# A transformer decoder block on one core: other waits in the first stage, another order at the two ends of cross attention

## The edit

Six things change.

- **Loads of the first normalisation.** Its scale and bias get a semaphore of their own, `w_norm`; ACT waits for those two before it scales half 0 and for the other six (`w_in`) only before it splits the context's weights. TensorE waits for no load.
- **Order on DVE at the start.** Five small memsets move behind the moments of half 0; the token subtractions of half 0 move ahead of the last group of weights and of the normalisation of half 1.
- **POOL in stage A.** Before it subtracts the tokens of half n + 1, POOL waits until DVE has normalised half n + 2 (`nx_ready`).
- **XA's weights.** The split of `wco` goes from DVE, between C and XA, to POOL, in SA's twelfth window (`ahead_c`, step -30).
- **XA's opening.** The first score goes to bank 4, which nothing in C's last steps still needs; the scores in banks 0 and 1 wait for the low parts that they need, one by one. The waits for all low parts of C and for all maxima go. The early tiles start one place earlier (half 3) and the last is no longer behind C's last product.
- **XA's close.** In the last two windows the sums over values for the second half of the queries go to bank 6, so they need not wait until bank 5 is turned out; scores then go round four banks instead of five.

```diff
-                    sp.dma_start(lns_sb[:, i, :], s.rearrange("(k p) -> p k", p=P)).then_inc(w_in, 16)
+                    sp.dma_start(lns_sb[:, i, :], s.rearrange("(k p) -> p k", p=P)).then_inc(w_in if i else w_norm, 16)
...
-            pe.wait_ge(w_in, 16 * 8)
             pe.wait_ge(consts_ok, 1)
...
-            act.wait_ge(w_in, 16 * 8)
+            act.wait_ge(w_norm, 16 * 2)
             act.wait_ge(ones_ok, 7)
             scaled(A, 0, 0, 0, 0)
             for k in range(KC):
                 tokens_high(0, 0, k)
+            act.wait_ge(w_in, 16 * 6)
...
             moments_a(0, 0)
+            ones_and_spare()
             heads_low(0)
             normalize(A, xt, 0, 0)
+            heads_low(1)
             moments_a(0, 1)
-            for c in range(1, 3):
-                heads_low(c)
-            normalize(A, xt, 1, 1)
             for k in range(KC):
                 tokens_low(0, 0, k)
+            heads_low(2)
+            normalize(A, xt, 1, 1)
...
                     if more:
                         deviation(A, 2 * (b + 1) + hf, hf)
+                        pool.wait_ge(A.nx_ready, 2 * (b + 1) + hf + 1)
                     for k in range(KC):
...
-        EARLY_X = {4: (1, 3), 5: (0, 1, 3), 6: (0, 2, 3), 7: (0, 1, 2, 3)}
+        EARLY_X = {3: (3,), 4: (1, 3), 5: (1, 3), 6: (0, 1, 2, 3), 7: (0, 1, 2)}
...
-        XA = Attention("X", False, LX, 2, qx_parts, kx_parts, vx_aug, cross_ctx, [0, 1, 4], [5], [(2, 3), (6, 7)],
+        XA = Attention("X", False, LX, 2, qx_parts, kx_parts, vx_aug, cross_ctx, [4, 0, 1], [5], [(2, 3), (6, 7)],
...
+        END_RING = {SA: 5, XA: 4}
...
-            return [y, *(a.s_banks[(use - at + c) % a.SB] for c in range(a.SB)), x][at % 5]
+            return [y, *(a.s_banks[(use - at + c) % a.SB] for c in range(a.SB)), x][at % END_RING[a]]
+
+        def acc_bank(a, v, hf):
+            return a.m_banks[1][0] if a is XA and v >= 4 * B - 2 and hf else a.acc[hf % a.AB]
+
+        def acc_free_for(a, v, hf):
+            n = 2 * v + hf
+            return 2 + n - a.AB + 1 - (a is XA and n > 2 * (4 * B - 2))
...
                     pe.wait_ge(a.exp_done, score_free(a, use))
+                    if a is XA and use in (1, 2):
+
+                        pe.wait_ge(C.lo_ready, 2 * 2 * B + use)
...
-                pe.wait_ge(a.m_free, 2 * a.MT + 1)
                 sequence(pe, a, slot)
...
-            pe.wait_ge(C.lo_ready, 2 + 2 * 2 * B)
             pe.wait_ge(SA.acc_free, 2 + 2 * 4 * B)
...
-            weights_split(wco_sb, wco_hi, wco_lo, 1)
...
+                if step == -30:
+                    pool.wait_ge(w_late, 16 * 4)
+                    pool.tensor_copy(wco_hi[:, :, :], wco_sb[:, :, :]).then_inc(wco_high, 1)
+                    pool.wait_ge(wco_high, 1)
+                    pool.tensor_tensor(wco_lo[:, :, :], wco_sb[:, :, :], wco_hi[:, :, :].bitcast(F32), ALU.subtract
+                                       ).then_inc(wco_low, 1)
```

More of the change, by code:

```diff
@@ L324, in score_bank @@
             x, y = a.m_banks[1]
-            return [y, *(a.s_banks[(use - at + c) % a.SB] for c in range(a.SB)), x][at % 5]
+            return [y, *(a.s_banks[(use - at + c) % a.SB] for c in range(a.SB)), x][at % END_RING[a]]
[4 more added lines that the diff above has]
+            return 2 + n - a.AB + 1 - (a is XA and n > 2 * (4 * B - 2))
         def score_free(a, use):
             at = use - 4 * a.NS * (4 * B - 2)
-            return a.SB + use + 1 - (a.SB if at < 0 else 4 if at < 5 else 5)
+            return a.SB + use + 1 - (a.SB if at < 0 else 4 if at < 5 else END_RING[a])
         LAG = 2
@@ L822, in scores @@
                     pe.wait_ge(a.exp_done, score_free(a, use))
+                    if a is XA and use in (1, 2):
+                        pe.wait_ge(C.lo_ready, 2 * 2 * B + use)
                     if use == 4 * a.NS * (4 * B - 2):
                         pe.wait_ge(a.m_free, (a.MT + 1) * 4 * B - 1)
-                    if use == 4 * a.NS * (4 * B - 2) + 4:
+                    if a is SA and use == 4 * a.NS * (4 * B - 2) + 4:
                         pe.wait_ge(a.m_free, (a.MT + 1) * 4 * B)
@@ L837, in weigh @@
                     if kb == 0:
-                        pe.wait_ge(a.acc_free, 2 + 2 * v + hf - a.AB + 1)
+                        pe.wait_ge(a.acc_free, acc_free_for(a, v, hf))
+                        if a is XA and v == 4 * B - 2 and hf:
+                            pe.wait_ge(a.m_free, (a.MT + 1) * 4 * B)
                     if s in a.diag:
@@ L845, in weigh @@
                         col = 8 * NV * kb + NV * (2 * i + w % 2)
-                        last = pe.matmul(bank[32 * i:32 * i + 32, a.acc[hf % a.AB], lo - HF * hf:lo - HF * hf + n],
+                        last = pe.matmul(bank[32 * i:32 * i + 32, acc_bank(a, v0, hf), lo - HF * hf:lo - HF * hf + n],
                                          v_cur[w // 2][:, col:col + 32],
@@ L983, in _ @@
             pe.wait_ge(XA.exp_done, XA.SB + 4 * 4 * B * XA.NS)
-            pe.wait_ge(w_low, 3)
+            pe.wait_ge(w_low, 2)
             for b in range(B - 1):
@@ L1292, in turn_sums @@
                     dve.wait_ge(a.pv_done, PROBS_STEPS + a.NS * v + a.last[hf] + 1)
-                    dve.transpose(oT[:, hf].rearrange("p c d -> p (c d)"), bank[:, a.acc[hf % a.AB], :]).then_inc(a.acc_free, 1)
+                    dve.transpose(oT[:, hf].rearrange("p c d -> p (c d)"), bank[:, acc_bank(a, v0, hf), :]).then_inc(a.acc_free, 1)
                 def invert(v0, b, hf):
```

30 lines of the change are left out of this document (14 added, 16 removed).

## What the kernel has to compute

```python
def _L0_xattn_ref(x, encoder_output, W_qkv, W_self_out, W_q, W_kv, W_cross_out, W1, b1, W2, b2, ...):
    nx = _ln(x, ln1_scale, ln1_bias)
    qkv = nx @ W_qkv                                        # 256 -> 768
    q, k, v = heads of qkv
    ctx = _attend(q, k, v, causal)                          # softmax(q k / 4) v, lower triangle
    x = x + ctx @ W_self_out
    q = _heads(_ln(x, ln2_scale, ln2_bias) @ W_q, B, L)
    k, v = heads of encoder_output @ W_kv                   # 154 keys
    x = x + _attend(q, k, v, None) @ W_cross_out
    return x + relu(_ln(x, ln3_scale, ln3_bias) @ W1 + b1) @ W2 + b2
```

## Where the time went without the edit

| what | us |
|---|---|
| median of three runs (lowest, highest) | 1006.68 (1005.05, 1007.86) |
| the profiled execution | 1010.27 |
| its span, first to last instruction | 1008.5 |
| TensorE busy | 970.3 (96%) |
| VectorE busy | 751.5 (75%) |
| ScalarE busy | 644.2 (64%) |
| GpSimd busy | 250.8 (25%) |

### Its profile

One profiled execution on the slowest core, in us unless ns is written; L12 is line 12 of the kernel. 1 busy time (PEld: TensorE's weight loads), 2 busy tenths in 40 slices (PEclk: granted clock), 3 DMA queues, 4 the chain that ended last, 5 costly groups with the idle time before them and its releaser, 6 DMA issues.

```text
span 1008.5 us, 20064 instructions
## 1 busy us (share of the span) xinstructions
PE 970.3 (96%) x7632; PEld 611.2 (61%) x7632; DVE 751.5 (75%) x1173; ACT 644.2 (64%) x1380; POOL 250.8 (25%) x444
## 2 busy tenths in 40 slices
PE   3899999999999999999999998999999999999998
PEld 2786665555555555555544664444444599999997
DVE  6778778999999999999942787688887644555542
ACT  4553337777777777777788334688887744445443
POOL 6422122232222222232244210011112222222210
PEclk9998999999999999999999998799999999999999
DMA  6696573131313232323414896234441111221001
GB/s 199 232 354 239 189 245 118 58 103 55 103 60 109 66 109 66 109 66 109 169 48 135 275 365 233 71 109 151 143 137 48 42 63 64 63 64 47 29 31 42
DMA packets 78272, 124.01 MB, mean 123 GB/s; under 512 B 10624, under 2 KB 51872, under 8 KB 73120
## 3 DMA queue, kind: packets, MB, share of 16 engines
q1 hardware_dynamic: 78176, 122.73, 37.1%
HBM read 72.48 MB, written 49.17 MB: 121 GB/s over the span
## 4 chain that ended last, share of the span: by engine, by line
PE 87%; DVE 9%; ACT 1%; issue 1%; DMA 1%; SPq 0%; POOL 0%; ACTq 0%; DVEq 0%
PE bank L847 20%; PE bank L828 18%; PE bank L706 11%; PE bank L687 10%; PE bank L688 9%; PE bank L689 9%; DVE mx L1203 6%; PE bank L882 3%; PE bank L679 3%; PE bank L714 2%; PE bank L674 2%; DVE nx_mem L1189 1%; PE bank L727 1%; ACT probs L1090 1%; DVE probs L1196 1%
## 5 line engine op out<-in xcount | busy, mean ns | idle before, releaser
L1090 ACT ACTIVATE probs<-bank 128x512 f32<-128x512 f32 (+3 forms) x1024 | 455.2, 526 | 123.6 <-PE bank L828 118.5
L1203 DVE TENSOR_REDUCE mx<-bank 128x2 f32<-128x1024 f32 (+5 forms) x416 | 433.9, 1083 | 43.2 <-PE bank L706 28.5
L828 PE MATMUL bank<-q_st,k_st 64*128 64x512 f32 (+3 forms) x1024 | 288.9, 431 | 5.7 <-ACT probs L1090 3.2
L828 PEld LDWEIGHTS bank<-q_st,k_st 64*128 64x128 f32 x1024 | 136.0, 186 | 180.7 <-ACT probs L1090 164.1
L847 PE MATMUL bank<-probs,nx_mem 128*32 128x512 f32 (+3 forms) x2048 | 232.0, 530 | 2.6 <-ACT probs L1090 1.3
L706 PE MATMUL bank<-k_st,q_st 62*128 62x154 f32 (+4 forms) x1280 | 228.1, 351 | 6.0 <-DVE mx L1203 4.0
L706 PEld LDWEIGHTS bank<-k_st,q_st 62*128 62x128 f32 x1280 | 145.5, 189 | 50.5 <-DVE mx L1203 33.3
L1554 POOL TENSOR_SCALAR_AFFINE_SELECT probs<-probs 128x256 f32<-128x256 f32 x256 | 103.8, 407 | 205.6 <-ACT probs L1090 205.1
L1563 POOL TENSOR_TENSOR oN<-oT,rs 128x256 f32<-128x256 f32 x64 | 41.6, 650 | 219.6 <-DVE rs L1298 219.5
L1137 ACT ACTIVATE hT<-bank,b_sb 128x512 f32<-128x512 f32 x64 | 44.2, 690 | 70.3 <-PE bank L689 70.3
L1446 DVE TENSOR_TENSOR hT_lo<-hT,hT_hi 128x512 fp32r<-128x512 f32 x64 | 42.7, 687 | 57.3 <-ACT hT_hi L1140 56.3
(11 more groups left out here) (122 smaller groups left out, 1280.1 us busy)
## 6 DMA issues: line engine op xcount, KB each, us to landing
q_st<-q_parts SPq DMA_DIRECT2D x48, 256.0 KB
q_st<-qx_parts SPq DMA_DIRECT2D x48, 256.0 KB
xt<-in_x_dram SPq DMA_DIRECT2D x16, 512.0 KB, 5.9
q_parts<-probs SPq DMA_DIRECT2D x16, 512.0 KB, 4.3
k_parts<-probs SPq DMA_DIRECT2D x16, 512.0 KB, 3.6
k_st<-k_parts SPq DMA_DIRECT2D x32, 256.0 KB
qx_parts<-probs SPq DMA_DIRECT2D x16, 512.0 KB, 6.7
v_aug<-vst_mem SPq DMA_DIRECT2D x8, 544.0 KB, 5.3
```

Source lines behind the costliest of these rows:

```text
L828: pe.matmul(bank[:, score_bank(a, use), 0:n], keys_of(a, v0)[rows, i // 2, P * kb:P * kb + P], q_st[w][rows, i // 2, lo:lo + n], start=Tru ...
L1090: act.activation(probs[:, use % NPT, 0:n], bank[:, score_bank(a, use), 0:n], ACT.Exp, scale=SCALE).then_inc(a.exp_done, 1)
L1203: dve.tensor_reduce(mx[:, par, part].rearrange("p (j y) -> p j y", j=2)[:, :, blocks.start:blocks[-1] + 1:blocks.step], banks[:, :, 0:len( ...
```

## Forecast, written ahead of the run

TensorE was taken as the bound (87% of the span), so other engines' stalls count only through its waits or clock; 1.8 + 5.0 + 3.5 + 5.9 + 0 - 0.3 = 15.9 us off the 1006.68 median gave 990.8 us, range 987.5 to 1001.

## Measured

Change in run time: -0.95%.

The changed kernel takes 999.83 us (997.03 to 1002.00) where the kernel before, measured beside it, takes 1008.05: a ratio of 0.9905, 95% interval 0.988 to 0.993. The forecast was 990.8 us and a gain of 15.9; the profiled execution went from 1010.27 to 1000.77 us, a gain of 9.5. The direction was right and the time lies in the range, near its upper end; six microseconds of the forecast gain are missing.

A forecast was written before the change was run, and what follows sets the result against it.

The forecast's parts named there:

- Parts 1 to 3: First stage: earlier start 1.8 us; POOL waiting for the normalisation 5.0 us in the first stretch, 3.5 in the second.
- rival (b): First stage, 80 to 90 us: the clock falls all the same, second stretch gains only 1.0 us, 993.3 us; chance 0.15 alone.
- rival (c): Nothing left of part 3 and Part 4; POOL's later subtractions delay TensorE 0.8 us in five halves, 1004.2 us; chance 0.04.
- the wait of a microsecond that was named as a sign: Start: TensorE was to wait about a microsecond in front of product s = 2.
- Part 4: Cross attention's (XA's) opening: new order and kept clock gain 5.9 us, bounds -1 and 7.0.
- the prize is the clock: XA's opening: itself wins at most 0.6 us; keeping the clock, 0.59 over 620 to 640 us, brings the larger gain.
- Rival (a): XA's opening: the clock falls all the same, the opening gains only 0.3 us, 996.4 us; chance 0.30.
- Rival (d): Slower: waits in half 6 lower the clock before XA, attention holds it there; four low windows give 1012 us; chance 0.04.
- The wait for rows that I named as a sign: XA's second window: with the clock kept, TensorE was to wait for row loads landing at 632.7 us.
- part 3: First stage, 80 to 90 us: shorter normalisation 1.0 us plus recovered clock 2.5, together 3.5 us; bounds 0.9 and 4.1.
- Part 5: Moving wco's split to POOL in SA: 0 us, at most 2.7 us of work in 5.30 us free before the mask.
- Part 6: XA's close: -0.3 us, between 0 and -0.8, as four score banks can give ACT its input late.

The follow-up runs named there:

- only self attention's wait filled: Changed kernel plus eight unread products in TensorE's wait ahead of self attention's first score: 1000.53 us, ratio 0.9903.
- only cross attention's: Changed kernel plus six unread products in TensorE's wait ahead of cross attention's third score: 996.83 us, ratio 0.987.
- all waits of the openings filled: Changed kernel plus unread products in TensorE's waits at both attention openings and in half 6: 996.94 us, ratio 0.9875.
- the last kernel without POOL's wait: Changed kernel with unread products in waits of openings, half 6 and close, old close, POOL's wait for the normalisation removed: 1004.27 us, ratio 0.994.

## Review

### Why the prediction was right or wrong

**Parts 1 to 3: right, 11.1 for 10.3.** Four corners give the end of the first stage: 143.65 us before; 139.82 and 139.66 with the new start alone; 135.69 and 134.12 with POOL's wait alone; 131.8 to 133.0 with both. So POOL's wait is worth 8 to 9.5 us beside the old start and about 7.4 beside the new one (forecast 8.5), and the start 1.5 to 4 us (forecast 1.8). The steps hold one by one: normalisations of 1.38 us, no stall near 37 us, a wait of 0.80 us where 1.82 stood, clock 1.00 in both stretches (rival (b) didn't happen, in any kernel with POOL's wait), and POOL's later subtractions held up nobody (rival (c)). In the times, with and without the rest, POOL's wait is worth 6.6 us. That the sum fits so well is in part luck: beside the new start POOL's wait gave a microsecond less than forecast, and the start more. Turned tokens come at 10.97 us, and product s = 2 begins at 22.38 us as forecast (the terms of that sum give 22.3, not 22.4), but without the wait of a microsecond that was named as a sign. The Trainium skill ("SBUF — State Buffer", section "SBUF: two separate sides") says that DVE and GpSimd share one pair of ports, which one of them holds for a whole instruction while the other stands still. The runs with and without the wait agree: 1.38 us against 6.92, 3.44 and 2.40, and nothing else in that stage was touched.

**Part 4: wrong, 1.2 for 5.9 in one profile, and nothing that holds. The step that failed is "the prize is the clock".** The waits in half 6 came as estimated (0.79 and 1.03 us for 0.8 and 1.2) and the order of the opening did what it should. But I let the clock stay up because the wait of 1.57 us was gone, and left three waits of 0.8 to 1.0 us in its place. Rival (a), at 0.30, is what happened, with 996.4 for it; my argument against it, two waits at the close that weren't followed by a lower clock, rested on one execution, and behind the close's waits the clock fell in five of the ten profiles in which they are open. Rival (d)'s first half happened as well (low for 3 us in half 6), its second half did not: the full clock was back at 604.4 us, and each low stretch ended by itself.

The wait for rows that I named as a sign did not come, not even where the clock was kept. And the 1.2 belongs to the execution, not to the new order: from the tokens of half 6 to the third window's turn, the three profiles of the new order with its waits open take 42.8, 44.8 and 43.1 us, the four of the old order 43.9, 43.8, 43.7 and 40.0. The last is the kernel with POOL's wait alone, where the same old opening was low for 7 us instead of 17. The arithmetic of the prize holds: 17.3 us to the first turn without a fall in half 6, and one steady window of 10.10 us, would be 27.4 us, an estimate, beside 33.3 before; with the openings' waits filled and their products' delay in it, 29.2 and 28.8 were measured.

**What no step had: the clock at places the change doesn't touch.** My sum took every stretch outside the change as it stood in one profile. The wait of 1.03 us at self attention's opening was passed at 1.00 there, and I counted nothing for it. In four of the seven profiles with that wait open the clock fell behind it (0.84 to 0.92 over 130 to 152 us), and in none of the seven with the wait filled; at cross attention's opening it fell in seven of seven (0.74 to 0.90 over 612 to 645 us), against three of seven, to 0.95, where waits there are filled.

These are few profiles; the granted clock over the whole of every run points the same way: 0.987 to 0.993 in the 13 runs of the changed kernel, 0.989 to 0.993 in the four with only self attention's wait filled, 0.993 to 0.998 in the four with only cross attention's, 0.994 to 0.998 in the four with all waits of the openings filled, 0.996 to 1.000 in the nine with the close filled as well and POOL's wait and the new start kept. The kernel before took its chances too: of its 32 runs beside the experiments 6 have 0.992 and take 1005.9 to 1007.3 us, the other 26 have 0.985 or 0.986 and take 1008.6 to 1012.7. Even the wait of 1.8 us in the first stage, whose clock part 3 counted, was followed by a fall in the kernel before and with the start alone, and not in the last kernel without POOL's wait. In the first profile after, the fall at self attention's opening took 2.5 us of what the first stage had won.

The right entry was a chance for each of the openings, before and after alike. The Trainium skill ("TensorE: Matmul & The Clock Gate", section "Part 1: The HAM clock gate (the "warmup" mystery)") says that the monitor behind the clock runs freely and does not start anew with a kernel, so that the moment at which the clock first rises differs between runs. It says this of the start; the two profiles of the changed kernel show a like difference for a fall. With the rule of the Trainium skill that is named with rival (a) the trace agrees at the openings, and not in steady cross attention, where the clock is 1.00.

What sets off a fall stays open even so. In four of the 14 profiles (self attention's wait filled, cross attention's wait filled, all waits of the openings filled, no wait of POOL) the clock was also low for 3 us near the end of self attention, from 534 or 542 us on, with TensorE idle for 0.1 us in all of the 12 us before. In the kernel with all waits of the openings filled:

```profile
530.00:533.80 3.80, 3.80 (x24) 1.51 (x24) 1.31 (x3) 3.80 (x9) 0.40 (x2) 1.00 0.01 2
533.80:537.20 3.40, 3.40 (x17) 0.91 (x20) 3.18 (x11) 2.62 (x7) 0.84 (x3) 0.50 0.49 155
```

The profile models the ends of matmuls, so short gaps between them may be hidden. No run here left TensorE's waits as they are and changed the thin matmuls of attention beside them, so what these add to a fall isn't known.

**Part 5: right.** The two instructions take 1.89 us where POOL had 5.30 free, and the mask behind them still waits 3.36 us for ACT.

**Part 6: right in kind, -0.55 for -0.3.** With four banks of scores ACT gets its input late once. ACT at the changed kernel's close:

```profile
777.18 2.06 ACT L1104 ACTIVATE probs<-bank 128x512 f32<-128x512 f32 x4 [0.64 <-PE bank L841]
```

In the kernel with the old close there is no such gap; from here to the first dense product ACT sets the pace, and TensorE's one wait of 1.97 us stands in the place of the old 0.91 and 1.35.

**The whole.** 10.3 + 5.9 - 0.3 was forecast; 11.1 - 2.5 + 1.2 - 0.55, and 0.2 between the marks, is what the first profile after shows.

### What to carry to other kernels

A stall's price in clock is a chance, not a term: where a wait of about a microsecond is left, or replaced by a shorter one, give it the frequency with which such waits were followed by a fall in several executions, and don't take a stretch at full clock in one profile as safe. Removing the cause of a stall (here one wait that keeps POOL off while DVE normalises) was worth 6.6 us with the other waits open and with them filled; rearranging the work around a wait gave nothing that could be measured, and keeping TensorE busy through the waits gave 3 to 5 us more than the change did (0.9855 to 0.9875 against 0.9905), less surely where the intervals overlap. The kernel with the start and POOL's wait, the old cross attention and unread products in the openings' waits has the lowest ratio here, 0.9855, though the intervals don't tell it from the other kernels with filled waits.

### What was not expected of the hardware

A low clock lasts longest behind cross attention's opening, where waits of 0.8 to 1.6 us stand open: 10 us in the changed kernel (618 to 628 us), 17 in the kernel before, 7 to 17 over seven profiles. In the first stage, at self attention's opening, in half 6 and at the close, so in attention and in products alike, it lasted 3 or 7 us. TensorE was busy through the long ones too (19.76 of 20 us over 620 to 640).

DVE's first two token subtractions took 1.83 us in the changed kernel's first profile and 1.29 in the kernel with cross attention as before, with POOL's subtractions of weights beside them in both. The records of the second of them and of POOL's first tell the two apart. The changed kernel:

```profile
14.88 1.22 DVE L1251 TENSOR_TENSOR nxT_lo<-nxT,nxT_hi 128x512 fp32r<-128x512 f32 x1
14.82 0.73 POOL L1527 TENSOR_TENSOR wv_lo<-wqkv_sb,wv_hi 128x256 fp32r<-128x256 f32 x1
```

The kernel with cross attention as before:

```profile
14.38 0.68 DVE L1248 TENSOR_TENSOR nxT_lo<-nxT,nxT_hi 128x512 fp32r<-128x512 f32 x1
14.45 1.20 POOL L1524 TENSOR_TENSOR wv_lo<-wqkv_sb,wv_hi 128x256 fp32r<-128x256 f32 x1
```

In both, the one that began 0.06 or 0.07 us earlier took its 0.7 us and the other took half a microsecond longer. No run set that order on purpose.
